# A fused attention, expert and feed-forward kernel: self-attention probabilities divided before the value product, output product without transposes

## The chip, the cores and the metric

The kernel runs on one core of one Trainium2 chip. The metric is the device time of one execution in microseconds (us), lower is better. TensorE is called PE here, its weight loads PEld, VectorE DVE, ScalarE ACT, GpSimd POOL, SyncE SP; "ACTq" and "SPq" are the queues on which ACT and SP issue DMAs. All data are float32.

## What is computed

The reference is a chain of two residual blocks over x of shape (32, 64, 512). The part that the change touches is the second attention, which runs on the output of the first (a paged-cache attention with 8 heads of 64):

```python
x = x + attn(cond(x))      # cond: cached attention; attn: 16 heads of 32, causal
x = x + ffn(cond2(x))      # cond2: one of 16 experts per sequence; ffn: routed rows only

# attn
q = x @ Wq.T + bq; k = x @ Wk.T + bk; v = x @ Wv.T + bv
scores = einsum('bhqd,bhkd->bhqk', q, k) / sqrt(hd)    # causal mask
probs = softmax(scores)
attn = einsum('bhqk,bhkd->bhqd', probs, v)
y = attn.transpose(0, 2, 1, 3).reshape(B, S, H) @ Wo.T + bo
```

Since each row of probs sums to 1, the bias of the values adds bv to every row of attn, and so bv @ Wo.T to every row of y.

## The kernel before

**Stages.** Every engine has its own instruction stream, written out by hand, and the streams meet only at semaphores (`sig`, `wait_ge`). There is no scheduler: the order in the code is the order on each engine. The stages are:

1. The setup, to about 127 us: 16 tiles of 128 rows are projected (`project`, L639), normalized, rotated and stored. `x_in` and the four pieces of `w_qkv` are loaded on ACT's queue, the lengths and the tables on SP's. DVE computes the cache indices beside this.
2. The fold, 127 to 192 us: PE multiplies the first attention's output weights into the second's query, key and value weights (`fold(n, ...)`, n = 0, 1, 2, L676, 16 products of 128x512 each), and in between runs the first attention of turn 0 (`attend(0, m)`, m = 1 to 8). ACT and DVE copy the results out of the PSUM banks (`copy_folded`).
3. Eight turns of four sequences (two tiles j of 128 rows). Turn d does the second attention and the expert of its four sequences, and between these pieces the first attention of turn d+1 (the calls under `if ahead >= 1`) and the key transposes of turn d+2. Each filler on PE covers the latency of what DVE and ACT do for the pieces around it. Turn 7 (`LAST`) has no filler; its gaps hold the first pieces of the routed stage.
4. The routed feed-forward on the 256 chosen rows, from 718 us to the end: its weights pass through a ring of six slots (`load_chunk`).

**The first attention** (`attend(t, m)` on PE): `scores` of pair m (L702), `weigh_values` of pair m-2 (L713), `turn_probs` of pair m-1 (six transposes, L724). DVE masks and divides, ACT takes the exponentials and copies transposed probabilities out.

**The second attention of a turn d**, in the order on PE: `key_columns` (L740), `query_columns` (L749), `self_scores` (L759), `values` for j = 0 and 1 (L768), `turn_self_probs` (L775, 8 transposes per j), `weigh_self_values` (L783), `turn_outputs` (L790, 4 transposes per j), `project_outputs` (L796), `turn_rows_of_x` (L802), `expert` (L811). Between them DVE does `mask_self` (L1553), `subtract_top` (L1560, L1562), `add_value_bias` (L1580), `sum_self` (L1566, L1568), half of the copies of transposed probabilities (L1701), the division of the outputs by the row sums (L1707) and `add_residual` (L1574). ACT does the exponentials of whole 128x1024 blocks (L1232, L1237), `copy_keys` (L1164), the other half of the probability copies (L1249) and the copies of transposed outputs (L1259).

The value product has the probabilities as stationary operand, so its result has rows of tokens and must be turned before the output product:

```python
mm = pe.matmul(bank[j][64 * b:64 * b + 64, h * T:(h + 1) * T], pa_t[:, j, h, b * T:(b + 1) * T],
               va[:, j, b, h * T:(h + 1) * T], start=True, stop=True)
```

**Loads around the last turn.** In turn 7 SP issues the input rows, then four expert matrices of 1 MB, then `ln1` and chunk 0 of the ring. `turn_rows(0, 0)` (L832) needs `ln1`, `routed_columns(0)` (L843) needs chunk 0 and ACT's `copy_rows` (L1205).

**POOL** gathers the cached and fresh rows for the keys of turn t (`gather_cached`, `gather_fresh`, L1823); `set_indices` (L1837) waits until the fourth value product of the turn that last used the buffer is done. It also makes the masks (`make_mask`, L1862 and L1864) and adds the output bias to the input rows (L1875).

## Time and profile before

| | |
|---|---|
| runs, median (lowest to highest) | 937.04 us (935.8 to 937.46), 3 runs |
| the profiled execution | 936.63 us, span 934.8 us |
| PE busy | 902.2 us, 97% of the span |
| DVE, ACT, POOL busy | 558.7, 397.5, 307.1 us |
| granted clock of PE, mean | 0.991 of full speed |

The span is that of the first to the last instruction; 1.8 us of the execution's time lie around it. In a timeline row the first number is the start from the span's begin, the second the time until the group's last instruction ends, and brackets hold the idle time of the engine before the group with what ended it. Ends of matmuls are modelled, so groups overlap by about 0.1 us; starts are the better measure. Each float32 product counts as two PE instructions (L843 x8 is four products), a transpose as one.

### The profile page before, as it was taken

Reading aid. Unit: us, or ns where it says so; the run is one execution under the profiler, and the core shown is the slowest. Engines: PE = TensorE matmul, PEld = TensorE weight load, DVE = VectorE, ACT = ScalarE, POOL = GpSimd, SP = SyncE. Lnnn points to the kernel's source line nnn. Section 1 sums busy time; section 2 is a strip of 40 time slices with the busy share of each in tenths; the row PEclk is TensorE's granted clock in tenths of the full one; section 3 lists DMA queues with packets and bytes.
Section 4 is the critical chain, followed back from the end, with each engine's and each line's share of the span. In section 5 each row is a group of like instructions: output and inputs, shape, how many; then the busy total and the mean of one; then the engine's idle time right before and its main releaser. Section 6 shows DMA issues by size and latency. Waiting matters only on the chain.

```text
span 934.8 us, 15887 instructions
## 1 busy us (share of the span) xinstructions
PE 902.2 (97%) x5243; PEld 556.6 (60%) x5243; DVE 558.7 (60%) x1384; ACT 397.5 (43%) x1428; POOL 307.1 (33%) x325
## 2 busy tenths in 40 slices
PE   7999999989999999999999999999989998999996
PEld 3444444557666666676577576576664456648862
DVE  6698742427648548459468467386474856407840
ACT  3888853444434534444435345445331115612000
POOL 6400046374544653662563564550301100000000
PEclk9999999979999999999999999999999999999998
DMA  6755452136246246246256265261495252033310
GB/s 210 185 191 189 152 169 79 39 114 220 58 146 223 61 155 218 58 158 219 87 170 204 79 207 162 104 224 39 167 380 225 96 211 81 2 137 133 127 54 22
DMA packets 48685, 134.54 MB, mean 144 GB/s; under 512 B 16027, under 2 KB 16123, under 8 KB 41202
## 3 DMA queue, kind: packets, MB, share of 16 engines
q1 hardware_dynamic: 33154, 103.66, 31.7%
q0 software_dynamic: 12576, 23.64, 8.7%
q10 hardware_dynamic: 2880, 6.29, 2.0%
q8 instruction: 41, 0.67, 0.3%
q14 instruction: 34, 0.28, 0.1%
HBM read 128.75 MB, written 21.55 MB: 161 GB/s over the span
## 4 chain that ended last, share of the span: by engine, by line
PE 77%; DMA 2%; issue 2%; DVE 2%; ACT 2%; POOL 1%; SPq 1%; POOLq 0%; ACTq 0%; DVEq 0%
PE bank L811 6%; PE bank L1048 6%; PE bank L843 6%; PE bank L796 6%; PE bank L740 6%; PE bank L768 5%; PE bank L749 5%; PE bank L713 5%; PE bank L724 5%; PE bank L702 5%; PE bank L676 3%; PE bank L1034 3%; PE bank L1070 3%; PE bank L759 3%; PE bank L690 2%; PE bank L783 2%
## 5 line engine op out<-in xcount | busy, mean ns | idle before, releaser
L639 PE MATMUL bank<-arena 128*128 128x512 f32 x256 | 114.6, 601 | 6.9 <-DMA arena<-in_w_qkv 6.9
L1171 ACT ACTIVATE arena<-arena 128x320 f32<-128x320 f32 x128 | 70.9, 557 | 99.7 <-DVE arena L1531 99.7
L1823 POOL DMA_INDIRECT arena<-kv_new,arena x80 | 79.8, 998 | 28.0 <-issue 24.7
L639 PEld LDWEIGHTS bank<-arena 128*128 128x128 f32 x256 | 48.1, 193 | 63.0 <-issue 62.4
L1531 DVE CUSTOM_DVE_ANT_0 arena<-bank,arena 128x320 f32<-128x320 f32 x128 | 57.7, 488 | 41.9 <-PE bank L702 28.8
L1177 ACT COPY arena<-bank 128x384 f32<-128x384 f32 x128 | 60.0, 481 | 37.8 <-PE bank L724 37.6
L1823 POOL DMA_INDIRECT arena<-in_cache,arena x64 | 66.2, 1034 | 29.4 <-issue 15.7
L1880 POOL TENSOR_TENSOR arena<-arena 128x512 f32<-128x512 f32 x16 | 25.3, 1584 | 127.8 <-DVE arena L1596 127.8
L1934 POOL DMA_INDIRECT out<-arena x2 | 2.0, 1007 | 196.8 <-DVE arena L1814 196.8
L1862 POOL TENSOR_SCALAR arena<-arena 128x320 f32<-128x320 f32 x32 | 45.2, 1414 | 58.8 <-DVE arena L1531 55.6
L1541 DVE TENSOR_SCALAR arena<-arena 128x320 f32<-128x320 f32 x128 | 60.1, 469 | 4.5
L740 PE MATMUL bank<-arena 128*128 128x256 f32 x256 | 59.6, 391 | 0.6 <-ACT arena L1182 0.6
L811 PE MATMUL bank<-arena 128*64 128x512 f32 x256 | 58.3, 598 | 0.4 <-ACT arena L1269 0.4
L768 PE MATMUL bank<-arena 128*64 128x256 f32 x512 | 58.5, 381 | 0.0
L843 PE MATMUL bank<-arena 128*128 128x512 f32 x128 | 57.6, 594 | 0.7 <-issue 0.7
L713 PEld LDWEIGHTS bank<-arena 128*64 128x64 f32 x768 | 41.4, 137 | 27.7 <-issue 26.9
L1048 PE MATMUL bank<-arena 128*128 128x256 f32 (+1 forms) x288 | 56.2, 356 | 1.4 <-ACT arena L1205 1.4
L796 PE MATMUL bank<-arena 128*128 128x512 f32 x128 | 57.5, 592 | 0.0
L740 PEld LDWEIGHTS bank<-arena 128*128 128x128 f32 x256 | 49.3, 195 | 13.1 <-issue 4.9
L749 PE MATMUL bank<-arena 128*128 128x256 f32 x256 | 56.9, 379 | 0.0
L713 PE MATMUL bank<-arena 128*64 128x128 f32 x768 | 56.9, 282 | 0.0
L724 PE MATMUL bank<-arena 128*128 128x128 f32 x384 | 55.7, 281 | 0.0
(195 smaller groups left out, 1661.4 us busy)
## 6 DMA issues: line engine op xcount, KB each, us to landing
arena<-in_w_exp SPq DMA_DIRECT2D x32, 1024.0 KB, 8.7
xh_rows<-arena SPq DMA_DIRECT2D x16, 512.0 KB, 2.6
arena<-in_f_qkv SPq DMA_DIRECT2D x8, 1024.0 KB, 11.4
arena<-in_w_main SPq DMA_DIRECT2D x10, 512.0 KB
arena<-in_x_t ACTq DMA_DIRECT2D x16, 256.0 KB, 3.0
kv_new<-arena SPq DMA_DIRECT2D x16, 256.0 KB, 2.1
q_turned<-arena SPq DMA_DIRECT2D x16, 256.0 KB, 2.3
arena<-q_turned SPq DMA_DIRECT2D x16, 256.0 KB, 2.9
```

The source lines that it names most:

```text
L639: mm = pe.matmul(bank[2 * u + part][:], x_in[:, u, k, :], w_qkv[:, k, 512 * part:512 * part + 512], start=(k == 0), stop=(k == KD - 1))
L713: mm = pe.matmul(bank[4][64 * g2:64 * g2 + 64, 3 * P:4 * P], kv[:, j, tile, CG * CHD + g * CHD:CG * CHD + (g + 1) * CHD], pc_t[:, (2 * m + ...
L724: mm = pe.transpose(bank[4 + s % 2][:, c * P:(c + 1) * P], pc[:, s % 8, c * P:(c + 1) * P], ident)
L740: mm = pe.matmul(bank[m // 2][:, (m % 2) * TT:(m % 2 + 1) * TT], w_a_k[:, k, m * P:(m + 1) * P], o_t[u][:, k, :], start=(k == 0), stop=(k ...
L749: mm = pe.matmul(bank[2 + m // 2][:, (m % 2) * TT:(m % 2 + 1) * TT], w_a_q[:, k, m * P:(m + 1) * P], o_t[u][:, k, :], start=(k == 0), stop ...
L768: mm = pe.matmul(bank[2 + j][64 * r:64 * r + 64, 256 * b:256 * b + 256], o_t[u][:, k, n * T:(n + 1) * T], w_a_v[:, k, 256 * r:256 * r + 25 ...
L796: mm = pe.matmul(bank[j][:], oa_t[u][:, j, k, :], w_a_o[:, k, :], start=(k == 0), stop=(k == KD - 1))
L811: mm = pe.matmul(bank[2 + j][64 * b:64 * b + 64, :], x_t[:, j, k, b * T:(b + 1) * T], w_exp[:, 2 * j + b, k, :], start=(k == 0), stop=(k = ...
L843: mm = pe.matmul(bank[4 + p % 4][:], ft[n][:, k, :], ring[:, slot, k, :], start=(k == 0), stop=(k == KD - 1))
L1048: mm = pe.matmul(bank[(3, 4, 5, 0)[f % 4]][:, w * S + cols.start:w * S + cols.stop], ring[:, SLOT[(c + w) % RING], k, (f % 4) * P:(f % 4 + ...
L1171: nc.scalar.activation(cols, cols, ACT.Exp, bias=neg_c[:, s % 4:s % 4 + 1], scale=-1.0, accum_out=sum_c[:, s % 4:s % 4 + 1]).then_inc(expe ...
L1823: return pool.indirect_dma_start(out=dst, out_offset=None, in_=table, in_offset=bass.IndirectOffsetOnAxis(ap=idx, axis=0), bounds_check=to ...
```

## The change

- **No output transposes.** `weigh_self_values` now has the values as stationary and the probabilities as moving operand, with the same number of products (32 a turn) and the same shapes. The result stands in PSUM with output columns on the partitions, as `project_outputs` needs it. `turn_outputs` is gone, and ACT copies the banks 0 and 1 straight into `oa_t`.
- **Division earlier.** Row sums can't be applied to the turned result, so DVE divides the probabilities themselves (`divide_self`, 128x1024 per j) ahead of `turn_self_probs`, which now waits for `sa_norm` and not for `sa_exp`. The division of the outputs (L1707) is gone.
- **Value bias.** `add_value_bias` on DVE is gone. ACT copies the values (`copy_values`, two copies of 64x512 per j). The bias enters once, as `bo + bv @ Wo`: four products of 128x512 on PE behind the first attention of turn 0, and one addition on DVE. `bv` is loaded as a 128x512 block.
- **Order on ACT.** The second exponential comes ahead of `copy_keys`; the four value copies stand around the last part of `copy_keys`.
- **Order on DVE.** Both sums and both divisions come ahead of `attend(d+1, 4)`, whose masks stood between the two sums.
- **Order on PE.** The output product of tile 0 stands ahead of the transposes of pair 5, that of tile 1 ahead of those of pair 6; `attend(d+1, 8)` moves behind `turn_rows_of_x`. In the fold, `attend` is called after every two products; part 3 and the bias product follow `attend(0, 8)`; the key transposes of turn 1 use banks 6 and 7. In the last turn `routed_columns(0)` stands ahead of `turn_self_probs`.
- **Loads.** SP issues the first `x_in` and the first piece of `w_qkv`, ahead of the lengths; ACT issues the other three pieces. In the last turn chunk 0 and `ln1` are issued ahead of the expert matrices.

The core of the diff:

```diff
@@ sync
+            sp.dma_start(x_in[:, 0], a["x_t"][0]).then_inc(xin_l[0], 16)
+            sp.dma_start(w_qkv[:, 0, :], a["w_qkv"][:, 0, :]).then_inc(s_wqkv[0], 16)
             sp.dma_start(len_all, a["lens_rep"]).then_inc(s_lens, 16)
...
             def load_experts(i):
+                if i == LAST:
+                    sp.wait_ge(pv_done.sem, pv_done.at(TURNS, 0))
+                    load_chunk(0)
+                    sp.wait_ge(z_done.sem, z_done.at(LAST, 0))
+                    sp.dma_start(ln1, a["ln1"].partition_broadcast(P)).then_inc(s_ln1, 16)
@@ tensor
             def turn_self_probs(d, j):
-                pe.wait_ge(sa_exp.sem, sa_exp.at(d, j + 1))
+                pe.wait_ge(sa_norm.sem, sa_norm.at(d, j + 1))
...
-                for h in range(HP):
-                    for b in range(2):
-                        mm = pe.matmul(bank[j][64 * b:64 * b + 64, h * T:(h + 1) * T], pa_t[:, j, h, b * T:(b + 1) * T],
-                                       va[:, j, b, h * T:(h + 1) * T], start=True, stop=True)
+                for b in range(2):
+                    for h in range(HP):
+                        mm = pe.matmul(bank[j][64 * (h % 2):64 * (h % 2) + 64, h // 2 * P + b * T:h // 2 * P + (b + 1) * T],
+                                       va[:, j, b, h * T:(h + 1) * T], pa_t[:, j, h, b * T:(b + 1) * T], start=True, stop=True)
                 mm.then_inc(pva.sem, 1)
-
-            def turn_outputs(d, j):
-                pe.wait_ge(oa_norm.sem, oa_norm.at(d, j + 1))
-                for c in range(4):
-                    mm = pe.transpose(bank[2 + j][:, c * P:(c + 1) * P], oa[:, j, c * P:(c + 1) * P], ident)
-                mm.then_inc(oa_tr.sem, 1)
...
+            fold(2, (2, 3, 0, 1), (3,))
+            pe.wait_ge(p_cop.sem, p_cop.at(0, STEPS))
+            for k in range(KD):
+                mm = pe.matmul(bank[5][:], bv[:, k * P:(k + 1) * P], w_a_o[:, k, :], start=(k == 0), stop=(k == KD - 1))
+            mm.then_inc(folded, 1)
@@ scalar
+            def copy_values(d, j):
+                act.wait_ge(va_done.sem, va_done.at(d, j + 1))
+                for r in range(2):
+                    rows_r = slice(64 * r, 64 * r + 64)
+                    ins = nc.scalar.copy(va[rows_r, j].rearrange("p b (h r d) -> p b h r d", r=2, d=AHD)[:, :, :, r, :],
+                                         bank[2 + j][rows_r, :].rearrange("p (b h d) -> p b h d", b=2, d=AHD))
+                ins.then_inc(va_cop.sem, 1)
...
                 if ahead >= 1:
                     attend(d + 1, 1 - u, 3)
-                    copy_keys(d + 1, 1, (0, 1), (0, 1))
                 act.wait_ge(sa_sub.sem, sa_sub.at(d, 2))
                 nc.scalar.activation(pa[:, 1], pa[:, 1], ACT.Exp).then_inc(sa_exp.sem, 1)
                 if ahead >= 1:
+                    copy_keys(d + 1, 1, (0, 1), (0, 1))
+                copy_values(d, 0)
+                if ahead >= 1:
                     copy_keys(d + 1, 1, (0, 1), (2,))
+                copy_values(d, 1)
@@ vector
+            def divide_self(d, j):
+                dve.wait_ge(sa_rec.sem, sa_rec.at(d, j + 1))
+                rows = pa[:, j].rearrange("p h b t -> p (h b) t")
+                nc.vector.tensor_tensor(rows, rows, rec_a[:, j].unsqueeze(2).to_broadcast([P, 2 * HP, T]), ALU.mult).then_inc(sa_norm.sem, 1)
...
+            dve.wait_ge(folded, 4)
+            nc.vector.tensor_tensor(bo, bank[5][:], bo, ALU.add).then_inc(folded_dve, 1)
```

What stands on PE between the setup and turn 0, before (L724 and L713 are `turn_probs` and `weigh_values`, L676 the fold, L690 the key transposes of turn 1, L740 `key_columns` of turn 0):

```order
L724 MATMUL bank<-arena 128x128 x6
L676 MATMUL bank<-arena 128x512 x2
L713 MATMUL bank<-arena 64x128 x6
L724 MATMUL bank<-arena 128x128 x6
L690 MATMUL bank<-arena 128x128 x10
L702 MATMUL bank<-arena 128x320 x2
L713 MATMUL bank<-arena 64x128 x6
L740 MATMUL bank<-arena 128x256 x16
```

and in the changed kernel (the same in its line numbers: L723, L712, L675, L689, L739; L947 is the bias product):

```order
L712 MATMUL bank<-arena 64x128 x6
L723 MATMUL bank<-arena 128x128 x6
L675 MATMUL bank<-arena 128x512 x4
L947 MATMUL bank<-arena 128x512 x4
L689 MATMUL bank<-arena 128x128 x10
L701 MATMUL bank<-arena 128x320 x2
L712 MATMUL bank<-arena 64x128 x6
L739 MATMUL bank<-arena 128x256 x16
```

The two fold products (L676) that stood ahead of pair 8's last pieces are now four (L675) and stand behind them; the four bias products come between these and the key transposes.

On PE in the second half of a turn, before:

```order
L713 MATMUL bank<-arena 64x128 x6
L790 MATMUL bank<-arena 128x128 x8
L724 MATMUL bank<-arena 128x128 x6
L796 MATMUL bank<-arena 128x512 x4
L702 MATMUL bank<-arena 128x320 x2
L713 MATMUL bank<-arena 64x128 x6
L724 MATMUL bank<-arena 128x128 x6
L796 MATMUL bank<-arena 128x512 x4
L713 MATMUL bank<-arena 64x128 x6
L724 MATMUL bank<-arena 128x128 x6
L802 MATMUL bank<-arena 128x128 x8
L690 MATMUL bank<-arena 128x128 x8
```

and now (L791 is `project_outputs`, L797 `turn_rows_of_x`, L806 `expert`):

```order
L712 MATMUL bank<-arena 64x128 x6
L791 MATMUL bank<-arena 128x512 x4
L723 MATMUL bank<-arena 128x128 x6
L701 MATMUL bank<-arena 128x320 x2
L791 MATMUL bank<-arena 128x512 x4
L712 MATMUL bank<-arena 64x128 x6
L723 MATMUL bank<-arena 128x128 x6
L797 MATMUL bank<-arena 128x128 x8
L712 MATMUL bank<-arena 64x128 x6
L723 MATMUL bank<-arena 128x128 x6
L689 MATMUL bank<-arena 128x128 x8
L806 MATMUL bank<-arena 64x512 x8
```

The eight transposes L790 have no counterpart, each output product stands one filler earlier, and a pair of fillers (L712, L723) now separates `turn_rows_of_x` from the key transposes and the expert.

On DVE in the middle of a turn, before:

```order
L1560 TENSOR_REDUCE arena<-arena 128x16
L1562 TENSOR_TENSOR arena<-arena 128x1024
L1580 TENSOR_TENSOR arena<-bank,arena 64x16x32 x4
L1566 TENSOR_REDUCE arena<-arena 128x16
L1568 RECIPROCAL arena<-arena 128x16
L1531 ISA arena<-bank,arena 128x320
L1531 ISA arena 128x1
L1531 ISA arena<-bank,arena 128x320
L1531 ISA arena 128x1
L1566 TENSOR_REDUCE arena<-arena 128x16
L1568 RECIPROCAL arena<-arena 128x16
L1538 RECIPROCAL arena<-arena 128x1
```

and now (L1570 and L1572 are `subtract_top`, L1576 and L1578 `sum_self`, L1583 `divide_self`, L1541 the mask of the first attention):

```order
L1570 TENSOR_REDUCE arena<-arena 128x16
L1572 TENSOR_TENSOR arena<-arena 128x1024
L1576 TENSOR_REDUCE arena<-arena 128x16
L1578 RECIPROCAL arena<-arena 128x16
L1583 TENSOR_TENSOR arena<-arena 128x1024
L1576 TENSOR_REDUCE arena<-arena 128x16
L1578 RECIPROCAL arena<-arena 128x16
L1583 TENSOR_TENSOR arena<-arena 128x1024
L1541 ISA arena<-bank,arena 128x320
L1541 ISA arena 128x1
L1541 ISA arena<-bank,arena 128x320
L1541 ISA arena 128x1
```

The four additions L1580 are gone, the two divisions L1583 stand in their place, and the masks of pair 4 come behind both.

## Rows read from the trace of the kernel before

**Rows 1.** The page, part 1: busy time, share of the span, instructions
```profile
PE 902.2 (97%) x5243; PEld 556.6 (60%) x5243; DVE 558.7 (60%) x1384; ACT 397.5 (43%) x1428; POOL 307.1 (33%) x325
```

**Rows 2.** The waits of engine PE: reason, us in total, times, longest
```profile
PE bank L639 <- DMA arena<-in_w_qkv: 6.9, 1, 6.9
PE bank L690 <- DMA arena<-kv_new,arena: 2.5, 1, 2.5
```

**Rows 3.** Timeline of PE, one turn: start us, us, instructions, [idle before]
```profile
367.78 0.44 PE L690 MATMUL bank<-arena 128*128 128x128 f32 x2
...
370.50 1.97 PE L775 MATMUL bank<-arena 128*128 128x128 f32 x16
...
378.45 1.09 PE L790 MATMUL bank<-arena 128*128 128x128 f32 x8
379.38 0.82 PE L724 MATMUL bank<-arena 128*128 128x128 f32 x6
...
401.82 7.20 PE L740 MATMUL bank<-arena 128*128 128x256 f32 x32
```

**Rows 4.** Timeline of DVE in the same turn
```profile
353.67 1.23 DVE L1541 TENSOR_SCALAR arena<-arena 128x320 f32<-128x320 f32 x1
...
362.85 0.39 DVE L1541 TENSOR_SCALAR arena<-arena 128x320 f32<-128x320 f32 x1
...
364.94 1.23 DVE L1562 TENSOR_TENSOR arena<-arena 128x1024 f32<-128x1024 f32 x1
366.09 1.39 DVE L1580 TENSOR_TENSOR arena<-bank,arena 64x512 f32<-64x512 f32 x2
...
369.32 1.22 DVE L1566 TENSOR_REDUCE arena<-arena 128x16 f32<-128x1024 f32 x1
370.58 0.26 DVE L1568 RECIPROCAL arena<-arena 128x16 f32<-128x16 f32 x1
```

**Rows 5.** Timeline of ACT in the same turn
```profile
363.96 1.09 ACT L1164 COPY arena<-bank 128x512 f32<-128x512 f32 x2
366.21 1.06 ACT L1237 ACTIVATE arena<-arena 128x1024 f32<-128x1024 f32 x1 [1.16 <-DVE arena L1562]
```

**Rows 6.** Timeline of PE from the setup into the first turn
```profile
194.81 2.22 PE L690 MATMUL bank<-arena 128*128 128x128 f32 x10 [2.54 <-DMA arena<-kv_new,arena]
...
201.09 9.08 PE L740 MATMUL bank<-arena 128*128 128x256 f32 x31 [0.64 <-ACT arena L1182]
```

**Rows 7.** Timeline of POOL, the gathers for the second turn's keys
```profile
180.06 0.19 POOL L1837 COPY arena<-arena 128x4 int32<-128x4 int32 x1 [6.94 <-PE bank L713]
```

**Rows 8.** Stretches: us, busy (instructions), granted clock, DMA share, GB/s
```profile
201.00:205.50 4.50, 4.41 (x11) 0.51 0.23 60
```

**Rows 9.** Timeline of PE in the last turn
```profile
692.16 0.66 PE L832 MATMUL bank<-arena 128*128 128x128 f32 x4 [1.00 <-DVE arena L1639]
...
694.88 1.09 PE L775 MATMUL bank<-arena 128*128 128x128 f32 x8 [1.19 <-DVE arena L1580]
695.81 3.60 PE L843 MATMUL bank<-arena 128*128 128x512 f32 x8
...
701.37 0.66 PE L790 MATMUL bank<-arena 128*128 128x128 f32 x4
...
702.79 7.06 PE L796 MATMUL bank<-arena 128*128 128x512 f32 x16
```

**Rows 10.** Timeline of all engines and queues at the start
```profile
1.23 0.39 SPq L457 DMA_DIRECT2D arena<-in_lens_rep  x1
...
1.91 0.41 ACTq L1079 DMA_DIRECT2D arena<-in_x_t  x1
...
8.53 0.48 DVE L1368 CAST arena<-arena 32x257 f32<-32x257 int32 x1 [4.16 <-DMA arena<-in_consts]
```

**Rows 11.** Timeline of ACT and its queue, the second projection's end
```profile
21.95 0.46 ACT L1112 COPY arena<-bank 128x256 f32<-128x256 f32 x1
22.86 0.35 ACTq L1092 DMA_DIRECT2D arena<-in_x_t  x1
```

More of the change, by code:

```diff
@@ L166, in block_kernel @@
             oa_t.append(ar.take(PT, KD, P))
-        at = ar.next
-        oa = ar.take(PT, D)
-        ar.next = at
         x_t = ar.take(PT, KD, P)
@@ L530, in _, with load_chunk @@
             sp.wait_ge(s_zero, 3)
+            chunks = [a["f_qkv"][c] for c in range(NQKV)] + [a["f_wo"][c] for c in range(4)]
+            for c in range(4):
+                chunks += [a["f_gate"][c], a["f_up"][c]]
+            chunks += [a["f_down"][c] for c in range(4)]
+            def load_chunk(c):
+                sp.dma_start(ring[:, SLOT[c % RING]], chunks[c]).then_inc(r_landed[SLOT[c % RING]], 16)
             def load_queries(t, j):
@@ L1255, in turn @@
                     exp_scores(d + 1, 11)
+                for j in range(PT):
+                    act.wait_ge(pva.sem, pva.at(d, j + 1))
+                    nc.scalar.copy(oa_t[u][:, j].rearrange("p k n -> p (k n)"), bank[j][:]).then_inc(oa_cop.sem, 1)
+                if ahead >= 1:
                     copy_outputs(d + 1, 1 - u, 4)
-                for j in range(PT):
-                    act.wait_ge(oa_tr.sem, oa_tr.at(d, j + 1))
-                    nc.scalar.copy(oa_t[u][:, j].rearrange("p k n -> p (k n)"), bank[2 + j][:]).then_inc(oa_cop.sem, 1)
-                if ahead >= 1:
                     exp_scores(d + 1, 12)
```

99 lines of the change are left out of this document (36 added, 63 removed).

## The prediction

> **What bounds the kernel now.** I read the page's busy times first, then the waits of PE, then timelines of one turn, of the seam between fold and turn 0, of the last turn and of the start. PE is busy for 97% of the span [rows 1], and its waits are single events: 6.9 us for the first weights and 2.5 us for gathered rows are the two largest [rows 2]. Neither ACT nor DVE is near it [rows 1]. So this kernel is the sum of PE's instructions plus a few gaps: a removed PE instruction is worth its full spacing, and an added wait costs its full length. The turns repeat: the next turn's key columns begin at 401.82 and take 7.20 us with no idle time before them [rows 3], and no wait of PE inside the seven turns with fillers appears among the long ones.
>
> **Part 1, the output transposes.** The eight transposes of a turn start at 378.45 and the filler behind them at 379.38, so they take 0.93 us of PE [rows 3]. In seven turns that is 6.5 us; turn 7 is counted in part 4. The value product keeps its count and shapes, with stationary and moving operand swapped, both 64 wide, and output halves that still alternate: I cost it at nothing.
>
> **Part 2, what now stands ahead of the self-probability transposes.** They waited for the exponential; now they wait for sum, reciprocal and division. On DVE the second subtraction starts at 364.94, and the next operation at 366.09 [rows 4]. There the first sum can begin. A sum takes 1.25 us to its successor and a reciprocal 0.28 [rows 4]. The division isn't in the trace; the nearest row is the subtraction of the same 128x1024 shape with the same kind of broadcast, 1.23 us, 1.15 to the next start [rows 4]. Two rounds of 1.25 + 0.28 + 1.15 are 5.4 us, and the second division ends at about 371.5. PE starts the 16 transposes at 370.50 and needs the second half 0.95 us later, at 371.45 [rows 3]. The first division is done at 368.8 and hidden; the second is late by about 0.1 us. Bounds: nothing if it ends 0.1 earlier, 1.4 us a turn if a division took as long as two.
>
> ACT gets four copies of 64x512 a turn and a new order. Its second exponential starts at 366.21 and takes 1.06 [rows 5]; the key copies stood ahead of it at 363.96 and now come behind, two in 1.09 [rows 5]. The first of them ends at about 367.8, just when PE wants its bank for the last two key transposes, 367.78 [rows 3]. The copies of 64x512 aren't in the trace; half the partitions, same length, so I take the 0.54 of a 128x512 copy [rows 5], with 0.3 and 0.7 (DVE's addition over the same data takes 1.39 for two [rows 4]) as ends. Then the first pair ends at 369.3 to 369.5 and the third key copy at about 369.8, which is when the scores ahead of 370.50 want it. So there are two or three places where PE arrives at the same moment as its input. I take 0.15 us a turn for all together, 1.0 us in seven turns, with 0 and 5.6 (0.8 a turn) as ends. Downstream, ACT copies the product directly, one copy of 0.54, under the scores and the value product that stand behind it on PE; before, a DVE pass, transposes and a copy lay there. The two products of pair 8 now cover ACT's copies ahead of the expert. Part 1 and 2 together: **-5.5 us**.
>
> **Part 3, the seam between fold and turn 0.** PE ends the fold's work at 192.27 and waits 2.54 us for the gathered rows of turn 1; it starts the key transposes at 194.81 [rows 6]. From there the granted clock is low: 0.51 in the stretch 201 to 205.5 [rows 8], the 1.2 GHz level, and key columns take 9.08 us [rows 6], against 7.20 at the 2.4 GHz level [rows 3]. From 192.27 to their end, 210.17, it is 17.9 us. POOL starts these gathers when the value product of pair 3 is done, at 180.06 [rows 7]. With two fold products between calls rather than sometimes four, this product comes four products earlier, 3.6 us by the four products of the same shape in [rows 9], so the rows land at about 191. And PE arrives later, at about 195.9, since the bias product costs it 3.6 us (the same row). The wait goes, and with it the reason for the low clock. Then: bias 3.6; key transposes, scores and value product, 5.64 us at the low clock up to the wait ahead of 201.09, here between 2.8 (half) and 5.64, I take 3.9, as half of it is waiting for ACT's copies; the wait for ACT's output copy, 0.64 before [rows 6], 0.9 now, as ACT has the folded copies (1.09) ahead of its exponentials; key columns 7.2. Sum 15.6, **-2.3 us**. Bounds: -4.1 with the lowest values, +1.1 if the clock is low all the same. The smaller fold pieces still leave 1.8 us of products plus the call itself between scores and their transposes, as several calls had before. DVE's addition to the bias, 0.7 us, lies under the key transposes.
>
> **Part 4, the last turn.** Here nothing fills PE's gaps. From the end of the values, 691.16, to the first output product at 702.79 it is 11.6 us: a wait of 1.00 for the normalized rows, 1.19 for the value bias on DVE, and 1.42 for the output transposes [rows 9]. Now `ln1` is there early; but ACT does two pairs of value copies ahead of `copy_rows`, so `routed_columns(0)` waits for it, about 1.95 us by the durations of [rows 5]. Then 0.5 (row transposes) + 1.95 + 3.5 (routed columns [rows 9]) + 0.95 (self-probability transposes) + 0.35 (their copies, not covered any more) + 2.0 (value products) is 9.25. **-2.4 us**, between -3.8 (the copies cheap) and -1.0.
>
> **Part 5, the start.** SP issues its first DMA at 1.23, ACT at 1.91 [rows 10]: the first tile and weights go out 0.68 us earlier. But two transfers now run beside each other, and SP's small ones go out 0.9 us later and behind 0.8 MB. DVE waits 4.16 us for them, until 8.53 [rows 10], and its chain leads to the third projection: ACT's last copy ends at 22.41, PE is free at 22.86 [rows 11]. The slack is 0.45 us. If the tables land 0.8 later, PE loses about 0.35 whatever it gained at the start. I take **+0.3**, from -0.7 to +4.3 (the time from 1.91 to the landing at about 6.9 doubled, less the 0.68).
>
> The Trainium skill (DMA: Bandwidth & Descriptors, section "Queues, rings and completion order") says that each DMA engine takes turns between the queues it has work for, packet by packet. By that rule the first weights share the engines with ACT's second piece, where before they had only their own queue's order; it speaks against this edit, and would give the second rival below. No row here shows two full queues at once.
>
> **Sum.** -5.5 - 2.3 - 2.4 + 0.3 = -9.9 on the profiled 936.63 us, 926.7. The median of the runs lies 0.4 above the profiled execution: **927.1 us**.
>
> **Rivals.**
> 1. The middle of the turn is tighter than I think: PE waits 0.75 us a turn rather than 0.15. For it: three arrivals within 0.1 us of the input. Against: each is late only by tenths, and a wait at the first shifts PE behind the others, so they don't add. +4.2, 931.3 us. Chance 0.12.
> 2. The start is late: two queues share the engines. The transfer part of the 4.96 us from 1.91 on, at most half, comes again: +2.5, less 0.68, 1.8 us, of which 0.3 is in the sum: 928.6 us. Chance 0.1. It lies inside the range of the forecast's sizes.
> 3. The clock falls again, in the last turn's gap of 1.95 us or at the seam. The low stretch at the seam costs 1.9 us in key columns alone, and about as much ahead of them [rows 6, 3]: +4, 931.1 us. For it: 2.54 us of idle time was followed by it. Against: behind gaps of 1.00 and 1.19 the four products of L843 took 3.60 us, the full rate (half of the 7.06 of the eight at L796 [rows 9]). Chance 0.12.
> 4. All small waits are nothing and the copies cheap: 6.5 + 3 + 3.3 + 0.3, 924 us. Chance 0.1.
> 5. Slower than before: the division is slowed by POOL. One 128x320 multiplication took 1.23 us in this turn, another 0.39 [rows 4]. If the division had the same factor of 3.2, two would cost 5.3 us more a turn, PE would wait about that in eight turns: 42 us, 969 us. It turns into a loss from 1.2 us more a turn (9.9 over 8). Against: the subtraction of the same shape, at the same place of the turn, took 1.23 there, and POOL stands idle then. Chance 0.03.
>
> The forecast, 925 to 929.5, has the remaining 0.53. The range leaves out little more than the fifth and the tails of the first, third and fourth: 923.8 to 931.2. A measurement of this kernel tells 0.2%, 1.9 us, from no change; faster 0.95, same 0.02, slower 0.03.
>
> **What would show it.** Turn period on PE 0.7 to 0.9 us shorter. The second half of the self-probability transposes waiting for the division by under 0.2 us. No wait for gathered rows at the seam, key columns of turn 0 at 7.2 us, granted clock 1.00. In the last turn a wait of about 2 us ahead of routed columns. A prediction wrong by more than 4 us would show as a PE wait in every turn, or as a second low stretch of the clock.

## The result, and the profile after

The changed kernel takes 932.24 us (median of 5 runs, 930.62 to 933.36), against 937.04 for the kernel before: ratio 0.9946, 95% interval 0.9934 to 0.9958. By the medians it is 4.8 us less, by the ratio 5.1, where 9.9 were forecast. Its profiled execution took 933.14 us, 3.5 less than the 936.63 of before. The mean granted clock is not the same in its five runs: 0.993, 0.996, 0.993, 0.997 and 0.998 in those of 933.14, 932.24, 933.36, 930.62 and 930.75 us. The profile below is of a run with 0.993, so its stretches of low clock are probably not all there in every run.

The page, part 1, and the waits of PE (reason, us in total, times, longest), changed kernel:

```profile
PE 900.3 (97%) x5187; PEld 550.7 (59%) x5187; DVE 548.1 (59%) x1353; ACT 414.5 (45%) x1460; POOL 307.3 (33%) x325
...
PE bank L638 <- DMA arena<-in_w_qkv: 5.9, 1, 5.9
PE bank L838 <- ACT arena L1202: 2.2, 1, 2.2
PE bank L638 <- ACT arena L1106: 1.8, 1, 1.8
...
PE bank L739 <- issue: 1.4, 1, 1.4
```

Against [rows 1, 2]: PE has 56 instructions fewer, as eight turns without transposes (64) and with the bias product (8) make it, but its busy time fell by only 1.9 us. The wait for gathered rows is gone and three others stand there. To place the difference I cut both spans at the same four places of PE's timeline: the end of the fold's products, the end of turn 0's key columns, the start of turn 1's and of turn 7's.

| stretch of the profiled execution | before, us | after, us | difference | forecast |
|---|---|---|---|---|
| start to end of fold (part 5) | 192.27 | 193.84 | +1.57 | +0.3 |
| seam, to end of key columns (part 3) | 18.11 | 17.43 | -0.68 | -2.3 |
| rest of turn 0 and turns 1 to 6 (parts 1, 2) | 454.60 | 449.84 | -4.76 | -5.5 |
| turn 7 and routed stage (part 4) | 269.82 | 270.29 | +0.47 | -2.4 |
| sum | 934.8 | 931.4 | -3.4 | -9.9 |

The row of L740 in [rows 6] has 31 of the 32 instructions. The whole group of before is:

```profile
201.09 9.29 PE L740 MATMUL bank<-arena 128*128 128x256 f32 x32 [0.64 <-ACT arena L1182]
```

It ends at 210.38, not at 210.17, and the table goes by that.

**A turn.** Timelines of the changed kernel, the same turn as in [rows 3 to 5]: PE, then ACT, then DVE (start, us, instructions):

```profile
367.23 0.41 PE L689 MATMUL bank<-arena 128*128 128x128 f32 x2
...
369.92 2.17 PE L776 MATMUL bank<-arena 128*128 128x128 f32 x16
```

```profile
366.51 1.06 ACT L1161 COPY arena<-bank 128x512 f32<-128x512 f32 x2
367.46 1.21 ACT L1208 COPY arena<-bank 64x512 f32<-64x512 f32 x2
368.69 0.38 ACT L1161 COPY arena<-bank 128x256 f32<-128x256 f32 x1
368.96 1.20 ACT L1208 COPY arena<-bank 64x512 f32<-64x512 f32 x2
```

```profile
366.97 1.23 DVE L1583 TENSOR_TENSOR arena<-arena 128x1024 f32<-128x1024 f32 x1
...
369.65 1.23 DVE L1583 TENSOR_TENSOR arena<-arena 128x1024 f32<-128x1024 f32 x1
```

The division takes 1.23 us, as the subtraction did. The second ends at 370.9, and the 16 transposes of probabilities (L776) take 2.17 us instead of 1.97: their second half is 0.20 late. A value copy takes 0.60, not 0.54. Four of the turns 1 to 6 are of this kind. Turns 2, 3 and 5 take 65.73 us to the next, turns 1 and 4, without the 0.20, 65.43, where it was 66.21; turn 6 takes 63.56 against 64.52.

**The seam.** PE (idle time before a group in brackets, with what ended it) and ACT, changed kernel:

```profile
193.84 3.60 PE L947 MATMUL bank<-arena 128*128 128x512 f32 x8
197.28 1.04 PE L689 MATMUL bank<-arena 128*128 128x128 f32 x8
198.61 0.44 PE L689 MATMUL bank<-arena 128*128 128x128 f32 x2 [0.29 <-ACT arena L1161]
199.56 0.81 PE L701 MATMUL bank<-arena 64*128 64x320 f32 x4 [0.51 <-issue]
200.30 0.88 PE L712 MATMUL bank<-arena 128*64 128x128 f32 x12
```

```profile
199.35 1.08 ACT L1150 COPY arena<-bank 128x512 f32<-128x512 f32 x2
201.08 0.56 ACT L1168 ACTIVATE arena<-arena 128x320 f32<-128x320 f32 x1 [0.65 <-DVE arena L1541]
...
202.19 0.25 ACT L1179 COPY arena<-bank 128x128 f32<-128x128 f32 x1
```

Stretches of PE in the same profile, here and in the last turn (us, busy and instructions, granted clock, DMA share, GB/s):

```profile
201.00:203.00 2.00, 0.64 (x5) 0.83 0.00 0
203.00:205.00 2.00, 2.00 (x6) 0.50 0.26 69
205.00:207.00 2.00, 2.00 (x9) 0.81 0.45 141
...
690.00:692.00 2.00, 1.94 (x3) 0.61 1.02 410
692.00:694.00 2.00, 2.00 (x4) 0.54 1.00 410
```

No wait for gathered rows. But PE waits 1.36 us ahead of the key columns of turn 0, for ACT's last output copy, which stands behind two exponentials; those wait for the scores of turn 1 and their masks. The granted clock then falls to 0.50, the 1.2 GHz level, and the key columns take 8.74 us.

**The last turn.** PE, against [rows 9], then ACT:

```profile
687.21 0.66 PE L827 MATMUL bank<-arena 128*128 128x128 f32 x4
690.06 5.37 PE L838 MATMUL bank<-arena 128*128 128x512 f32 x8 [2.19 <-ACT arena L1202]
695.27 1.91 PE L776 MATMUL bank<-arena 128*128 128x128 f32 x16
...
699.20 4.14 PE L791 MATMUL bank<-arena 128*128 128x512 f32 x9
```

```profile
686.89 2.42 ACT L1208 COPY arena<-bank 64x512 f32<-64x512 f32 x4
689.33 0.59 ACT L1202 COPY arena<-bank 128x512 f32<-128x512 f32 x1
```

PE waits 2.19 us for the copied rows (ACT's L1202), which stand behind the four value copies (L1208). Behind that wait the four products of `routed_columns(0)` take 5.37 us instead of 3.60, with the granted clock at 0.61 and 0.54.

**The start.** SP's queue, DVE and PE, against [rows 10, 11]:

```profile
1.23 0.39 SPq L453 DMA_DIRECT2D arena<-in_x_t  x1
1.68 0.42 SPq L454 DMA_DIRECT2D arena<-in_w_qkv  x1
2.14 0.43 SPq L455 DMA_DIRECT2D arena<-in_lens_rep  x1
5.90 7.59 PE L638 MATMUL bank<-arena 128*128 128x512 f32 x11 [5.90 <-DMA arena<-in_w_qkv]
9.39 0.18 DVE L1374 CAST arena<-arena 128x16 f32<-128x16 int32 x1 [9.39 <-DMA arena<-in_consts]
10.71 0.28 DVE L1378 CAST arena<-arena 32x257 f32<-32x257 int32 x1 [0.66 <-DMA arena<-in_consts]
21.14 0.21 DVE L1400 RECIPROCAL arena<-arena 128x12 f32<-128x12 f32 x1
24.33 7.12 PE L638 MATMUL bank<-arena 128*128 128x512 f32 x16 [1.81 <-ACT arena L1106]
```

PE starts 0.97 us earlier, but the small loads are late: DVE's first operation starts 5.7 us later than before, the one on the tables (8.53 before) 2.2 later. DVE has 21 comparisons to make before its first reciprocal, for which ACT, and behind ACT the third projection, wait.

### The profile page after: what moved, and what is told of

Same layout as the page of the kernel before. It is cut to its first block, busy times and chain, and to the rows that moved or that the text cites. A ratio compares the mean times of both kernels' runs of the same rounds, so it can differ in the third digit from the quotient of the medians.

```text
span 931.4 us, 15759 instructions
## 1 busy us (share of the span) xinstructions
PE 900.3 (97%) x5187; PEld 550.7 (59%) x5187; DVE 548.1 (59%) x1353; ACT 414.5 (45%) x1460; POOL 307.3 (33%) x325
## 4 chain that ended last, share of the span: by engine, by line
PE 80%; ACT 2%; DVE 2%; issue 1%; POOL 0%; ACTq 0%; POOLq 0%
PE bank L739 6%; PE bank L791 6%; PE bank L838 6%; PE bank L806 6%; PE bank L1046 6%; PE bank L750 6%; PE bank L712 6%; PE bank L723 5%; PE bank L769 5%; PE bank L701 5%; PE bank L675 4%; PE bank L760 3%; PE bank L1032 3%; PE bank L1068 3%; PE bank L689 2%; PE bank L784 2%
## 5 line engine op out<-in xcount | busy, mean ns | idle before, releaser
L638 PE MATMUL bank<-arena 128*128 128x512 f32 x256 | 115.5, 604 | 7.7 <-DMA arena<-in_w_qkv 5.9
L1541 DVE CUSTOM_DVE_ANT_0 arena<-bank,arena 128x320 f32<-128x320 f32 x128 | 57.8, 489 | 42.2 <-PE bank L701 29.1
L838 PE MATMUL bank<-arena 128*128 128x512 f32 x128 | 59.3, 609 | 2.9 <-ACT arena L1202 2.2
L739 PE MATMUL bank<-arena 128*128 128x256 f32 x256 | 59.1, 389 | 1.4 <-issue 1.4
L791 PE MATMUL bank<-arena 128*128 128x512 f32 x128 | 59.0, 604 | 0.0
L806 PE MATMUL bank<-arena 128*64 128x512 f32 x256 | 58.3, 597 | 0.0
L739 PEld LDWEIGHTS bank<-arena 128*128 128x128 f32 x256 | 49.0, 194 | 13.4 <-issue 6.4
L712 PE MATMUL bank<-arena 128*64 128x128 f32 x768 | 56.2, 280 | 0.0
L712 PEld LDWEIGHTS bank<-arena 128*64 128x64 f32 x768 | 40.9, 136 | 25.3 <-issue 23.4
L723 PE MATMUL bank<-arena 128*128 128x128 f32 x384 | 55.7, 281 | 0.0
```

The source lines that it names most:

```text
L638: mm = pe.matmul(bank[2 * u + part][:], x_in[:, u, k, :], w_qkv[:, k, 512 * part:512 * part + 512], start=(k == 0), stop=(k == KD - 1))
L712: mm = pe.matmul(bank[4][64 * g2:64 * g2 + 64, 3 * P:4 * P], kv[:, j, tile, CG * CHD + g * CHD:CG * CHD + (g + 1) * CHD], pc_t[:, (2 * m + ...
L723: mm = pe.transpose(bank[4 + s % 2][:, c * P:(c + 1) * P], pc[:, s % 8, c * P:(c + 1) * P], ident)
L739: mm = pe.matmul(bank[m // 2][:, (m % 2) * TT:(m % 2 + 1) * TT], w_a_k[:, k, m * P:(m + 1) * P], o_t[u][:, k, :], start=(k == 0), stop=(k ...
L791: mm = pe.matmul(bank[j][:], oa_t[u][:, j, k, :], w_a_o[:, k, :], start=(k == 0), stop=(k == KD - 1))
L806: mm = pe.matmul(bank[2 + j][64 * b:64 * b + 64, :], x_t[:, j, k, b * T:(b + 1) * T], w_exp[:, 2 * j + b, k, :], start=(k == 0), stop=(k = ...
```

## The experiments

In the texts on record, theory A of e1 to e6 and of e10 is one part or the whole of this account: the shortfall is three separate losses, namely small loads behind weights on their own queue, ACT's order at the seam, and ACT's order plus the low clock in the last turn. In e7, e8 and e9 theory A is what the text there says. The other letters are rivals, each told in its text. No run brings the output transposes back, so the main gain is read from the turns' periods and not tested by itself. The runs of before that go with each group have medians of 937.05, 937.08 and 937.50.

**e1, first loads as before.**

```diff
-            sp.dma_start(x_in[:, 0], a["x_t"][0]).then_inc(xin_l[0], 16)
-            sp.dma_start(w_qkv[:, 0, :], a["w_qkv"][:, 0, :]).then_inc(s_wqkv[0], 16)
...
-            for k in range(1, KD):
+            act.dma_start(x_in[:, 0], a["x_t"][0]).then_inc(xin_l[0], 16)
+            for k in range(KD):
```

> The changed kernel with the first loads issued as before (ACT: first x_in and all four pieces of w_qkv; SP: the small loads first). Theory A (the small loads land late behind the weights, DVE's setup chain ends late, and the third projection waits): the 1.81 us wait of PE ahead of the third projection goes, PE starts at 6.9 instead of 5.9, and the query transposes of tile 0 start at 29.5 instead of 31.3; 1.7 us faster than the changed kernel. Rival B (the start is compensated later, since DVE and ACT have slack over 16 tiles): no change, within 0.3 us at the fold.

Measured: 930.32 us (928.65 to 931.28), ratio 0.9922 [0.9909, 0.9936], 1.9 less than the changed kernel. PE starts at 7.30, DVE's first operation at 3.57, and nothing waits ahead of the third projection. The waits of the other two places are unchanged. Of the 2.5 us between the two profiles only 1.1 stand at the end of the fold (192.76 against 193.84); 1.6 are the key columns of turn 0, which happened to run at full clock here (7.17 us). The size of the loss rests on more profiles: with the new loads the fold ends at 193.71 to 196.30 us in five (the changed kernel, e2 to e5), with the old ones at 192.18 to 193.05 in six (before, e1, e6, e7, e9, e11). So the edit of the loads is a loss by itself, and it also makes the start differ more from run to run.

**e2, first reciprocal behind 16 of the 21 comparisons.**

```diff
             for k in range(WSLOTS):
+                if k == 16:
+                    invert_root(0, 0)
...
-            invert_root(0, 0)
```

> The changed kernel with its new first loads, and DVE's first reciprocal (of tile 0) placed behind the 16th of the 21 table comparisons instead of behind the last. Theory A (it is only DVE's chain of small work that holds the third projection): the wait ahead of the third projection goes and the earlier first projection counts; query transposes of tile 0 start at 28.6 to 28.8, 2.6 us earlier than in the changed kernel. Rival C (the projection waits for something else that lands late, such as the constants): a wait of 1 us or more stays ahead of the third projection.

Measured: 931.82 us (931.5 to 933.85), ratio 0.995 [0.9936, 0.9963]: no gain. Timelines of ACT, then PE, in this run:

```profile
19.75 2.56 ACT L1106 ACTIVATE arena<-bank,arena 128x64 f32<-128x64 f32 x12 [1.20 <-DVE arena L1392]
...
27.50 2.56 ACT L1106 ACTIVATE arena<-bank,arena 128x64 f32<-128x64 f32 x12 [2.07 <-DVE arena L1392]
```

```profile
22.67 7.12 PE L638 MATMUL bank<-arena 128*128 128x512 f32 x16 [0.57 <-ACT arena L1106]
```

The first wait fell from 1.81 to 0.57 us, so rival C falls, but the reciprocal of the second tile now comes at the end of DVE's backlog, and the fold ends at 194.03, no earlier than 193.84. The 2.6 us of theory A did not come. DVE has the same work in less time; its order only chooses which tile pays.

**e3, routed rows copied ahead of the values on ACT, last turn.**

```diff
+                if d == LAST:
+                    copy_rows(0, 0)
                 copy_values(d, 0)
...
-                if d == LAST:
-                    copy_rows(0, 0)
```

> The changed kernel with one call moved: in the last turn ACT copies the transposed routed rows (0.6 us) ahead of the four value copies (2.4 us). Theory A (PE waits 2.19 us for this copy, and the idle time brings the low clock, which makes the four routed products 5.37 us instead of 3.60): the wait shrinks to 0.3 us, the products take 3.6 us, the output products of the last turn start 3.5 us earlier than in the changed kernel, unless the self-probability transposes now wait for the value copies or the second division, which would leave 2.5 to 3.0. Rival D (the low clock comes from elsewhere, such as the load of the DMA): the wait shrinks but the products still take over 5 us.

Measured: 928.95 us (928.22 to 930.16), ratio 0.9908 [0.9894, 0.9923], 3.3 less than the changed kernel. PE in the last turn, and at the third projection of the same run:

```profile
688.78 3.68 PE L838 MATMUL bank<-arena 128*128 128x512 f32 x8 [0.77 <-ACT arena L1202]
```

```profile
24.22 8.81 PE L638 MATMUL bank<-arena 128*128 128x512 f32 x16 [1.95 <-ACT arena L1106]
```

The wait is 1.42 us shorter and the products 1.69 faster: 3.1. The 0.77 that stays, where 0.3 was expected, is the way through ACT: it begins the copy when the transposed rows are there, and the copy takes 0.59. The second row shows the low clock at another place, behind the wait of 1.95 us at the start, where the profile of the changed kernel had 7.12 behind 1.81.

**e4, last value product of turn 0 ahead of the scores of turn 1, on PE and ACT.**

```diff
             turn_keys(1, 0, (6, 7), (0, 1, 2))
-            scores(1, 0)
             weigh_values(0, PAIRS_T - 1)
+            scores(1, 0)
...
             copy_keys(1, 0, (6, 7), (0, 1, 2))
+            copy_outputs(0, 0, PAIRS_T - 1)
             copy_folded(2, (2, 3))
             exp_scores(1, 0)
             exp_scores(1, 1)
-            copy_outputs(0, 0, PAIRS_T - 1)
```

> The changed kernel with the last value product of turn 0 (0.8 us) ahead of the first scores of turn 1 on PE, and ACT's copy of its result ahead of the folded copies and the exponentials. Theory A (key columns of turn 0 wait 1.36 us because that copy stands behind two exponentials, and the idle time brings the low clock): the waits of 0.51 and 1.36 us shrink to 0.2 or less together, key columns take 7.2 us instead of 8.7, 3 us in all where the low clock was there, 1.7 us otherwise. Rival E (the copies are late for another reason, or the low clock comes all the same): key columns still take over 8.5 us.

Measured: 929.98 us (927.53 to 931.28), ratio 0.9917 [0.9902, 0.9932], 2.3 less. PE's timeline:

```profile
198.85 0.88 PE L712 MATMUL bank<-arena 128*64 128x128 f32 x12
...
200.39 5.90 PE L739 MATMUL bank<-arena 128*128 128x256 f32 x26
```

The waits of 0.51 and 1.36 us are both gone, and the key columns start 6.68 us behind the fold instead of 8.69, at full clock.

**e5, PE kept busy in the gap of the last turn.** The transposes are thrown away.

```diff
                     turn_rows(0, 0)
+                    for k in range(16):
+                        pe.transpose(bank[0][:, (k % 4) * P:(k % 4 + 1) * P], fh[0][:, (k % 4) * P:(k % 4 + 1) * P], ident)
                     routed_columns(0)
```

> The changed kernel with one addition, work that is thrown away: in the last turn, between the four transposes of the routed rows and the routed columns, PE turns the same block sixteen more times into a bank that is free there (16 transposes took 1.91 us in this turn). The columns still start when ACT's copy of the rows is done, at about 690.1, so nothing moves but what PE does in the 2.19 us ahead of them. Theory A (the low granted clock in the routed columns follows PE's idle time): the wait shrinks to about 0.3 us, the four products take 3.6 us instead of 5.37, the granted clock there is about 1, and the kernel with useless work is 1.7 us faster than the changed one, about 930.5. Rival D (the clock falls at this place for another reason, such as the load of the other engines or the transfers of the expert weights): the products keep 5.37 us, no gain, 932.2.

Measured: 932.11 us (930.41 to 932.48), ratio 0.9942 [0.9929, 0.9956]: the median did not move. PE in the last turn, and at the start:

```profile
688.64 1.91 PE L875 MATMUL bank<-arena 128*128 128x128 f32 x16
691.00 3.68 PE L838 MATMUL bank<-arena 128*128 128x512 f32 x8 [0.45 <-ACT arena L1204]
```

```profile
25.20 8.72 PE L638 MATMUL bank<-arena 128*128 128x512 f32 x16 [2.56 <-ACT arena L1108]
```

At the place in question theory A holds: the same products at the same point, with useless work ahead of them, take 3.68 us, and from turn 7's key columns to the output product it is 36.41 us instead of 38.09. Rival D falls. The 1.7 us are not seen in the total. In this profile the start was worse: small loads still 0.6 us later, a wait of 2.56, and the low clock behind it (0.50 from 25 to 28 us), so that the fold ended 2.5 us later than in the changed kernel's profile. That the other four runs had such a start too is not shown; they weren't profiled. So what useful gain the filled gap brings is shown at its place, and not in the median.

**e6, the three repairs together** (edits of e1, e3 and e4).

> The changed kernel with three repairs together: first loads as before; in the last turn ACT copies the routed rows ahead of the values; at the seam the last value product of turn 0 stands ahead of the scores of turn 1 on PE, and its copy ahead of the folded copies on ACT. If the three losses lie at separate places and add (theory A for each): 1.9 + 3.3 + 2.3 = 7.5 us below the changed kernel's 932.2, so about 924.8 us, with no low stretch of the clock at the seam or in the last turn. Rival E (part of each single gain was only a clock that happened to stay high in those runs, so they overlap): 927 to 928.5.

Measured: 925.68 us (925.02 to 926.37), ratio 0.9875 [0.986, 0.989]: 6.6 less than the changed kernel, 11.4 less than before. No low stretch at the three places (key columns 7.20, routed columns 3.68, third projection without a wait). The single gains add up to 7.5; 0.9 is missing. The result lies between the two texts: 924.8 is just below the lowest run, and rival E's 927 is above the highest. Rival E's reason, that part of the single gains was a clock that differs from run to run, can hold for the missing 0.9; e1 above is a case of it, but no run measures it. This version beats both kernels, and its runs lie within 1.4 us, against 2.7 for the changed kernel.

**e7, e6 without the bias product and DVE's addition.**

```diff
-            for k in range(KD):
-                mm = pe.matmul(bank[5][:], bv[:, k * P:(k + 1) * P], w_a_o[:, k, :], start=(k == 0), stop=(k == KD - 1))
-            mm.then_inc(folded, 1)
...
-            dve.wait_ge(folded, 4)
-            nc.vector.tensor_tensor(bo, bank[5][:], bo, ALU.add).then_inc(folded_dve, 1)
```

> The combined version without the four bias products and DVE's addition, so the bias of the values is left out. Theory A (the gathered rows now land ahead of PE even without the cover of these products: the last gather is issued at 190.2, rows were there 2.9 us after the last issue before, so at 193.1, and PE would arrive at 193.7): the whole 3.44 us comes back, 921.3 us, no wait for gathered rows. Rival F (the bias products only stand where the wait of 2.54 us stood): a wait for gathered rows of 1 to 3 us returns, perhaps with the low clock behind it, and the gain is under 2.5 us.

Measured: 922.03 us (921.49 to 922.73), ratio 0.9838 [0.9823, 0.9853], 3.65 less than e6. This kernel leaves the values' bias out. The key transposes start at 193.05, right behind the fold, with no wait. So the bias product costs its full length and hides nothing. The earlier gathers alone remove the wait: in the changed kernel POOL starts them at 178.34, 1.72 before [rows 7], though PE is late by 1.6 from the start.

**e8, e6 with the fold's calls as before.**

```diff
-            fold(2, (2, 3, 0, 1), (0,), (0, 1))
+            fold(2, (2, 3, 0, 1), (0,))
             attend(0, 3)
-            fold(2, (2, 3, 0, 1), (0,), (2, 3))
+            fold(2, (2, 3, 0, 1), (1,), (0, 1))
             attend(0, 4)
...
             attend(0, 7)
+            fold(2, (2, 3, 0, 1), (3,), (2, 3))
             attend(0, 8)
-            fold(2, (2, 3, 0, 1), (3,))
```

> The combined version with the fold's calls between the pieces of the first attention as before the change (two or four products, and two ahead of the last pieces of pair 8), the bias product kept. Theory A (with the bias product in front, the smaller pieces buy nothing): the gathers start 1.7 us later, rows at about 194.8, PE arrives at 197.2: no wait, the same time within 0.3 us. Rival G (the smaller pieces are what removes the wait): a wait for gathered rows of about 1 us or more, and up to 3 us slower with the clock.

Measured: 927.01 us (926.72 to 927.4), ratio 0.9893 [0.9877, 0.9908], 1.3 more than e6. Both missed. PE's timeline:

```profile
193.72 3.71 PE L945 MATMUL bank<-arena 128*128 128x512 f32 x8 [0.79 <-ACT arena L1173]
197.27 1.03 PE L687 MATMUL bank<-arena 128*128 128x128 f32 x8
```

There is no wait for gathered rows, as A says. But the bias product must wait until ACT has copied pair 8's turned probabilities out, and the four fold products that now stand between are what covers that: 0.79 us of wait. Counted from PE's first product, the key columns start 1.2 us later than in e6, and this wait is the larger part of it. Covering it is what the new order of the fold is good for.

**e9, e6 without the divisions.**

```diff
-                nc.vector.tensor_tensor(rows, rows, rec_a[:, j].unsqueeze(2).to_broadcast([P, 2 * HP, T]), ALU.mult).then_inc(sa_norm.sem, 1)
+                dve.sem_inc(sa_norm.sem, 1)
```

> The combined version without DVE's two divisions a turn (the probabilities stay undivided; the signal to PE is sent after the reciprocal). Theory A (the division is under fillers in the seven turns, apart from the 0.12 and 0.20 us that some turns showed): periods of 65.4 us, at most 0.3 us less in each of the turns that had 65.7, so 0.5 to 1.5 us in all, and in the last turn, where PE waits for ACT and not for DVE, nothing: 924.5 to 925.2 against 925.7. Rival H (the division holds PE up in every turn through DVE's later work): more than 0.4 us a turn, under 923.

Measured: 924.67 us (924.38 to 925.53), ratio 0.9866 [0.985, 0.9883], 1.0 less than e6; from turn 0's key columns to turn 7's 456.75 us instead of 457.72. This kernel leaves the division out. Sixteen divisions, 19.7 us of DVE, cost the kernel about 1.0 us. Its exact size is less sure: the ranges of the two kernels' runs overlap, and the same stretch took 456.98 to 458.01 us in nine other profiles with the division and without the low clock in it. Rival H, which wanted less than 923 us, falls.

**e10, e6 with the first tile alone on SP.**

```diff
+            sp.dma_start(x_in[:, 0], a["x_t"][0]).then_inc(xin_l[0], 16)
             sp.dma_start(len_all, a["lens_rep"]).then_inc(s_lens, 16)
...
-            act.dma_start(x_in[:, 0], a["x_t"][0]).then_inc(xin_l[0], 16)
             for k in range(KD):
```

> The combined version with the first input tile (256 KB) on SP ahead of the lengths, and all four weight pieces (512 KB each) on ACT. Theory A (the small loads are late by what stands ahead of them on their own queue): with 256 KB instead of 768 KB ahead, DVE's first operation starts at 5 to 6.5 us, between the 3.6 of the combined version and the 9.4 of the changed kernel, the table operation at about 9.3, no wait ahead of the third projection, and PE starts 0.4 us earlier, at about 6.9: 925.3 us, or 925.7 if the start is bound by the tables. Rival B (two queues share the engines, whatever stands on them): DVE's first operation stays near 9.4, PE waits 1 us or more ahead of the third projection, 927.5.

Measured: 926.38 us (926.05 to 926.77), ratio 0.9882 [0.9865, 0.9898], 0.7 more than e6. Timelines of DVE, then PE:

```profile
7.21 0.18 DVE L1373 CAST arena<-arena 128x16 f32<-128x16 int32 x1 [7.21 <-DMA arena<-in_consts]
...
10.12 0.31 DVE L1377 CAST arena<-arena 32x257 f32<-32x257 int32 x1 [2.25 <-DMA arena<-in_consts]
```

```profile
6.72 16.14 PE L637 MATMUL bank<-arena 128*128 128x512 f32 x32 [6.72 <-DMA arena<-in_w_qkv]
23.72 7.12 PE L637 MATMUL bank<-arena 128*128 128x512 f32 x16 [0.85 <-ACT arena L1105]
```

DVE's first operation starts at 7.21, between 3.56 (nothing ahead on SP) and 9.39 (768 KB ahead), so what stands ahead on the own queue matters, and rival B's 9.4 does not hold. But it is later than the 5 to 6.5 of A, and the tables (10.12) are later than its 9.3. The own queue is not the whole of it either: the tile had landed at 3.8 us, and the constants that DVE waits for, 2.5 KB issued at 2.14, landed at 7.1, while ACT's weights were moving. In the kernel before, where only small loads stand on SP's queue, the first two (issued at 1.23 and 1.68) landed 1.8 and 2.0 us after their issue, and the last, 46.9 KB issued at 3.08, 5.3 us after. How the delay divides between the own queue and the transfers of the other one stays open. PE's first product at 6.72 is hardly early (6.76 to 7.30 in the other profiles with the weights on ACT's queue), and the wait of 0.85 us is new. So 256 KB is already too much for the slack there.

**e11, e6 with the routed columns behind the transposes of the probabilities.**

```diff
                     turn_rows(0, 0)
-                    routed_columns(0)
                 turn_self_probs(d, 0)
                 pe.wait_ge(va_cop.sem, va_cop.at(d, 2))
                 turn_self_probs(d, 1)
+                if d == LAST:
+                    routed_columns(0)
```

> The combined version with the first routed columns behind the transposes of the last turn's probabilities, as before the change. Part 4 of the prediction says that the columns cover the division there: without them PE waits about 1.7 us for the first division and about 1.8 for the second, and the output product starts 2.5 us later, 928.2 us. If the low clock follows these waits as it followed the one of 2.19 us, another 1 to 2 us: up to 930. Rival: the copies of the probabilities (0.6 us) are now covered, and the waits run beside ACT's value copies: 926.5 or less.

Measured: 930.7 us (930.25 to 931.02), ratio 0.993 [0.9914, 0.9947], 5.0 more than e6. PE in the last turn:

```profile
684.47 1.09 PE L774 MATMUL bank<-arena 128*128 128x128 f32 x8 [1.61 <-DVE arena L1583]
687.24 1.94 PE L774 MATMUL bank<-arena 128*128 128x128 f32 x8 [1.68 <-DVE arena L1583]
688.98 5.40 PE L836 MATMUL bank<-arena 128*128 128x512 f32 x8
```

From key columns to output product it is 40.22 us instead of 34.98, 5.2 more, of which the low clock is 1.72 in the columns and 0.9 in the second eight transposes, and the rest 2.6, the forecast without the clock. So placing the columns ahead, as the change does, is right; what failed was ACT's order around it.

## Why the prediction was right or wrong

The sign was right, and so was the main gain, as far as the periods of the turns show it. The sum was 5.1 us too low by the medians, outside the range, and all four terms missed on the same side. Against the profiled execution it was 6.4 us too low, as that run had both low stretches.

**Parts 1 and 2, -5.5, measured -4.76.** Right in mechanism. The 0.93 us a turn of the transposes is gone, and the stalls average 0.27 us in the six measured periods (0.93 less 3.98 / 6) against 0.15 taken: the second division is late by 0.20 rather than 0.1, and the last key transposes by 0.12, in four of these six turns. Rival 1 (0.75 a turn) and rival 5 (division slowed by POOL) fall: e9 gives the division about 1.0 us in all. Rival 4 (all small waits nothing) falls by the same stalls.

**Part 3, -2.3, measured -0.68.** The step "the wait goes, and with it the reason for the low clock" failed. The wait for the rows went. The bias product (3.44) and the stretch of pieces (3.9 taken, 197.28 to 201.17 measured) came as taken. But the "0.9 now" for ACT's output copy measured 1.36, as its two exponentials wait for scores and masks and not only for the folded copies, and behind it the clock fell: 1.54 us. The price of the low clock was read too small as well, 1.9 us from 31 of 32 instructions where the whole group cost 2.1, and the seam of before was 18.11 and not 17.9. I had tied the low clock to one wait of 2.54; a shorter one at the same place can be followed by it too. The low clock isn't there each time: in five profiled runs with the same wait of 1.36 us (the changed kernel, e1, e2, e3, e5) the key columns took 8.74 once and 7.17 four times.

**Part 4, -2.4, measured +0.47.** Three terms. From the end of the values to the output product it was 11.99 us, where 9.25 were taken. First, "+ 3.5 (routed columns)" measured 5.21 by its start to the next, the low clock behind a wait of 2.19: rival 3, to which I gave 0.12. e5 shows the idle time as its cause: with the gap filled the same products at the same point took 3.68. Second, "0.95 (self-probability transposes)" was a slip: 0.95 is eight transposes, and here are sixteen, 1.9 by [rows 3]. Third, the wait was 2.19 and not 1.95 (value copies of 0.60), and the row transposes ahead of it took 0.66, not 0.5. The copies of probabilities gave 0.35 back. My argument against rival 3, the full rate behind 1.00 and 1.19 in [rows 9], was read from two short gaps with work between them, and carried to one twice as long.

**Part 5, +0.3, measured +1.57.** The step "if the tables land 0.8 later" failed: 2.2 later, and the first small load 5.7. I added issue times (0.9) and gave the 768 KB ahead of them on the same queue almost nothing, though the text names them. e1 takes the edit back and wins 1.9 us. How much of the delay is the own queue and how much the other one's transfers, e10 leaves open. The forecast's early weights came true (PE 0.97 us earlier), so rival 2 as I told it, late first weights, did not happen; its price of 1.8 us over the time before was near by luck.

The Trainium skill (DMA: Bandwidth & Descriptors, section "Queues, rings and completion order") states two things here. On each DMA engine a queue's descriptors are taken in their order: the trace agrees, the weights issued at 1.68 land at 5.8, and the small loads behind them, issued at 2.14 and 2.62, at 7.8 and 9.3. And the engines take turns between queues: no run isolates this; that e10's 256 KB cost 3.6 us, when weights run on ACT's queue beside them, would fit it.

**Of what would show it:** the periods were 0.5 to 1.0 us shorter (0.7 to 0.9 said); no wait for gathered rows, as said; key columns at 7.2 and clock 1.00, not so in the profile; about 2 us of wait in the last turn, as said, but not what follows it.

## What to carry to other kernels

On a kernel that is 97% one engine, what is removed from that engine pays for the most part (here 0.66 of 0.93 us a turn), and the loss comes from the small waits that the new order opens on the others: follow each newly ordered copy to what stands ahead of it on its engine, and what those wait for. Large loads moved ahead of small ones on a queue delay them by far more than their issue (here by 3.6 us behind 256 KB and 5.8 behind 768 KB, beside weights on the other queue); ask which engine's chain begins with the small ones. Price a gap of about 2 us on PE at the gap plus the 1.5 to 1.7 us that the low clock cost behind such gaps here, and expect that to differ from run to run.

## What the runs showed of the hardware

- The low level of PE's clock (1.2 GHz) followed the wait of 2.54 us at the seam of before, single waits of 2.18 and 2.19 us in the last turn in all four profiles that had one (the changed kernel, e1, e2, e4), waits of 1.95 and 2.56 at the start, and one of 1.36 in one of five; it did not follow waits of 1.81 and 1.38 (e4) at the start, nor the single ones of 1.09 and less. For PE's first products, which come behind 5.9 to 7.3 us without work and wait for loads between them, the profiles give 1.00 too. Two waits of 1.61 and 1.68 with 1.1 us of work between them (e11) were followed by it, 1.00 and 1.19 [rows 9] were not. Behind single waits it cost 1.5 to 1.7 us in the changed kernel and e1 to e5, 2.6 in e11, and 2.1 in the key columns of before alone. It isn't in every run: the changed kernel's run of 930.75 us has the mean clock of e6 (0.998), whose profile shows no low stretch at the three places.
- Sixteen useless transposes in the gap of 2.19 us kept the clock up, and the four products behind them ran 1.69 us faster (e5).
- ACT's copy of 64x512 from a bank takes 0.60 us, one of 128x512 0.53 to 0.59: half the partitions saved nothing here. The smaller copy writes in another pattern, so what the partitions alone do is not isolated.
